# A gathered low-rank update: A's table copied in order through five banks, stores split over two queues, and TensorE adding x for the last tile and a half

### What is the reference?

```python
def _L0_cond_ref(x, A, B, adapter_ids):
    B_sel = B[adapter_ids]          # A: 8 x 1024 x 16, B: 8 x 16 x 1024
    A_sel = A[adapter_ids]
    Bx = jnp.einsum('bni,bri->bnr', x, B_sel)
    out = jnp.einsum('bnr,bor->bno', Bx, A_sel)
    return out * SCALING            # SCALING = 1.0
x = x + _L0_cond_ref(x, L0_cond_A, L0_cond_B, itok_B_3_7)
```

### What was edited?

Each copy of an A bank to `a_table` now walks its 512 columns in the order in which they are written, and reads PSUM with a stride (before, the other way round). The fifth of the eight banks goes to `bx_bank[1]`, so `down` of duo 1 waits for that copy; `a_pair(2)` and `a_pair(3)` stand earlier in TensorE's order. x comes in 13 loads in place of 15. The stores of tiles 0 to 11 are issued by ScalarE, at duos 5, 7 and 9, the others by SyncE in 13 stores. For tile 29 and the second half of tile 31, TensorE brings x into the PSUM bank by a product with the identity and sums the low-rank product on top; ScalarE copies the sum out. Tile 28, tile 30 and the first half of tile 31 stay with VectorE. The last duo's split is made ahead of the doubling and the addition of the duo before it.

```diff
@@ -26,7 +26,8 @@
     K_UP = 4 * RANK
     UNITS = 4
     B_UNITS = 2
-    A_BANKS = 4
+    A_BANKS = 5
+    A_BANK_OF = (0, 1, 2, 3, 4, 0, 1, 2)
     A_BY_ACT = (1, 3, 5)
     A_BY_DVE = (0, 2, 4, 6, 7)
     B_HOME, A_HOME, PARTS_HOME, TURNED_HOME = TILES - 1, TILES - 2, TILES - 4, TILES - 6
@@ -41,10 +42,10 @@
     rows = x.rearrange("s t d -> (s t) d").rearrange("(n p) d -> p n d", p=P)
     out_rows = out.rearrange("s t d -> (s t) d").rearrange("(n p) d -> p n d", p=P)
 
-    LOADS = [(t, t + 1) for t in range(6)] + [(t, t + 2) for t in range(6, 12, 2)]
-    LOADS += [(t, t + 4) for t in range(12, 24, 4)] + [(24, 26), (26, 30), (30, 32)]
-    STORES = ([(t, t + 4) for t in range(0, 12, 4)] + [(t, t + 2) for t in range(12, 24, 2)]
-              + [(t, t + 1) for t in range(24, TILES)])
+    LOADS = [(t, t + 1) for t in range(4)] + [(t, t + 2) for t in range(4, 10, 2)]
+    LOADS += [(t, t + 4) for t in range(10, 30, 4)] + [(30, 32)]
+    STORES_BY_ACT = {5: (0, 4), 7: (4, 8), 9: (8, 12)}
+    STORES = [(12, 16)] + [(t, t + 2) for t in range(16, 24, 2)] + [(t, t + 1) for t in range(24, TILES)]
     LOAD_OF = {tile: n for n, (first, end) in enumerate(LOADS) for tile in range(first, end)}
 
     ctx = ExitStack()
@@ -105,12 +106,16 @@
         parts_done = sem("parts_done")
         y_filled = sem("y_filled")
         y_drained = sem("y_drained")
+        sum_filled = sem("sum_filled")
+        sum_copied = sem("sum_copied")
 
         block = ctx.enter_context(nc.Block())
 
         def a_bank(a):
-            half = a % A_BANKS // 2
-            return y_banks[a % 2][:, half * BANK:(half + 1) * BANK]
+            n = A_BANK_OF[a]
+            if n == A_BANKS - 1:
+                return bx_bank[1][:, :]
+            return y_banks[n % 2][:, n // 2 * BANK:(n // 2 + 1) * BANK]
 
         def a_raw(split):
             size = PER_SPLIT * PER_ROW * RANK
@@ -122,10 +127,10 @@
                     .rearrange("p (l t r) -> p l t r", t=2, r=RANK)[:, :, part, :])
 
         def a_columns(a):
-            return a_table[:, a * BANK:(a + 1) * BANK].rearrange("k (i m) -> k m i", i=SQUARE)
+            return a_table[:, a * BANK:(a + 1) * BANK].rearrange("k (i m) -> k i m", i=SQUARE)
 
         def a_filled_columns(a):
-            return a_bank(a).rearrange("k (m i) -> k m i", i=SQUARE)
+            return a_bank(a).rearrange("k (m i) -> k i m", i=SQUARE)
 
         def own_tokens(duo, first_row, end_row):
             blocks = (bx_parts[duo % 2][first_row:end_row, :, :]
@@ -143,9 +148,16 @@
                     sp.wait_ge(a_rounded_done, PAIRS)
                 sp.dma_start(x_all[:, first:end, :], rows[:, first:end, :]).then_inc(x_loaded[n], 16)
             for first, end in STORES:
-                sp.wait_ge(y_drained, end)
+                if end <= TILES - 3:
+                    sp.wait_ge(y_drained, end)
+                elif end == TILES - 2:
+                    sp.wait_ge(sum_copied, HALVES)
+                else:
+                    sp.wait_ge(y_drained, first)
+                if end == TILES:
+                    sp.wait_ge(sum_copied, HALVES + 1)
                 sp.dma_start(out_rows[:, first:end, :], x_all[:, first:end, :]).then_inc(stored, 16)
-            sp.wait_ge(stored, 16 * len(STORES))
+            sp.wait_ge(stored, 16 * (len(STORES) + len(STORES_BY_ACT)))
 
         @block.gpsimd
         def _(pool):
@@ -221,7 +233,7 @@
                 if j == 0:
                     pe.wait_ge(twice_filled, PAIRS)
                 for e in range(2):
-                    before = 2 * j + e - A_BANKS
+                    before = A_BANK_OF[2 * j + e] if 2 * j + e >= A_BANKS else None
                     if before in A_BY_ACT:
                         pe.wait_ge(a_copied_act, A_BY_ACT.index(before) + 1)
                     if before in A_BY_DVE:
@@ -247,6 +259,8 @@
             def down(duo, first, end):
                 if first == 0:
                     pe.wait_ge(b_gathered, duo + 1)
+                    if duo == 1:
+                        pe.wait_ge(a_copied_dve, A_BY_DVE.index(A_BANKS - 1) + 1)
                 pe.wait_ge(t_copied, B_UNITS + UNITS * duo + (3 if end <= HALF else 4))
                 for c in range(first, end):
                     for k in range(DUO_SEQS):
@@ -286,18 +300,56 @@
                 if duo + 1 < DUOS:
                     transpose_unit(duo + 1, 0)
                     transpose_unit(duo + 1, 1)
+                if duo == 0:
+                    a_pair(2)
                 down(duo, 0, HALF)
                 if duo == 0:
-                    a_pair(2)
+                    a_pair(3)
                 if duo + 1 < DUOS:
                     transpose_unit(duo + 1, 2)
                     transpose_unit(duo + 1, 3)
-                if duo == 0:
-                    a_pair(3)
                 down(duo, HALF, CHUNKS)
-                if duo:
+                if 0 < duo < DUOS - 1:
                     up(duo - 1)
-            up(DUOS - 1)
+            def product(bank, duo, k, h, start, stop):
+                ranks = slice(h * K_UP, (h + 1) * K_UP)
+                return nc.tensor.matmul(bank, bx_parts[duo % 2][ranks, k, :], a_duo[duo % 2][ranks, k, :],
+                                        start=start, stop=stop)
+
+            def x_into(bank, tile, h):
+                nc.tensor.matmul(bank, ident[:, :], x_all[:, tile, :][:, h * BANK:(h + 1) * BANK],
+                                 start=True, stop=False)
+
+            before, end = DUOS - 2, DUOS - 1
+            for h in range(HALVES):
+                x_into(t_bank[h][:, :], TILES - 3, h)
+            pe.wait_ge(a_gathered, before + 1)
+            pe.wait_ge(parts_done, before + 1)
+            pe.wait_ge(y_drained, 2 * before - 1)
+            for s in range(PER_TILE):
+                for h in range(HALVES):
+                    last = product(y_banks[0][:, h * BANK:(h + 1) * BANK], before, s, h, s == 0, s == PER_TILE - 1)
+            last.then_inc(y_filled, 1)
+            for s in range(PER_TILE):
+                for h in range(HALVES):
+                    last = product(t_bank[h][:, :], before, PER_TILE + s, h, False, s == PER_TILE - 1)
+            last.then_inc(sum_filled, 1)
+
+            pe.wait_ge(a_gathered, end + 1)
+            pe.wait_ge(parts_done, end + 1)
+            pe.wait_ge(y_drained, 2 * before)
+            for s in range(PER_TILE):
+                for h in range(HALVES):
+                    last = product(y_banks[1][:, h * BANK:(h + 1) * BANK], end, s, h, s == 0, s == PER_TILE - 1)
+            last.then_inc(y_filled, 1)
+            pe.wait_ge(y_drained, 2 * before + 1)
+            for s in range(PER_TILE):
+                last = product(y_banks[0][:, 0:BANK], end, PER_TILE + s, 0, s == 0, s == PER_TILE - 1)
+            last.then_inc(y_filled, 1)
+            x_into(bx_bank[before % 2][:, :], TILES - 1, 1)
+            for s in range(PER_TILE):
+                last = product(bx_bank[before % 2][:, :], end, PER_TILE + s, 1, False, s == PER_TILE - 1)
+            last.then_inc(sum_filled, 1)
 
         @block.scalar
         def _(act):
@@ -346,11 +398,17 @@
                 copy_x(0, unit)
             copy_a(A_BY_ACT[0])
             for duo in range(DUOS):
+                if duo in STORES_BY_ACT:
+                    first, end = STORES_BY_ACT[duo]
+                    act.wait_ge(y_drained, end)
+                    act.dma_start(out_rows[:, first:end, :], x_all[:, first:end, :]).then_inc(stored, 16)
                 if duo + 1 < DUOS:
                     copy_x(duo + 1, 0)
                     copy_x(duo + 1, 1)
                 if duo == 0:
                     copy_a(A_BY_ACT[1])
+                if duo == DUOS - 1:
+                    split_high(duo)
                 if duo:
                     double_parts(duo - 1)
                 if duo + 1 < DUOS:
@@ -358,8 +416,16 @@
                     copy_x(duo + 1, 3)
                 if duo == 0:
                     copy_a(A_BY_ACT[2])
-                split_high(duo)
+                if duo + 1 < DUOS:
+                    split_high(duo)
             double_parts(DUOS - 1)
+            act.wait_ge(sum_filled, 1)
+            for h in range(HALVES):
+                nc.scalar.copy(x_all[:, TILES - 3, :][:, h * BANK:(h + 1) * BANK],
+                               t_bank[h][:, :]).then_inc(sum_copied, 1)
+            act.wait_ge(sum_filled, 2)
+            nc.scalar.copy(x_all[:, TILES - 1, :][:, BANK:D],
+                           bx_bank[(DUOS - 2) % 2][:, :]).then_inc(sum_copied, 1)
 
         @block.vector
         def _(dve):
@@ -402,12 +468,19 @@
                 nc.vector.tensor_tensor(here, product, here, ALU.add).then_inc(y_drained, 1)
 
             split_rest(0)
-            for duo in range(1, DUOS):
+            for duo in range(1, DUOS - 1):
                 add_x(duo - 1, 0)
                 split_rest(duo)
                 add_x(duo - 1, 1)
-            add_x(DUOS - 1, 0)
-            add_x(DUOS - 1, 1)
```

(9 more changed lines are left out.)

### What does the profiler show before the change?

The page is one execution under the profiler, slowest core; times in us unless marked ns, Lnnn a source line. Parts: engine busy times, 40 slices in busy tenths (PEclk is TensorE's granted clock), DMA queues, the critical chain, the costliest instruction groups (busy, mean ns, idle before and its releaser), DMA issues.

```text
span 90.5 us, 3576 instructions
## 1 busy us (share of the span) xinstructions
PE 78.2 (86%) x1445; PEld 60.2 (66%) x1445; DVE 62.7 (69%) x111; ACT 59.3 (66%) x152; POOL 62.8 (69%) x141
## 2 busy tenths in 40 slices
PE   3996999789999999999999999999999999662400
PEld 3994777668787878687878787877787777421100
DVE  0309998539595959586877869595949594999910
ACT  1329899967686959696969696959595858151000
POOL 6102991699999999989797979697959693630000
PEclk9999999999999999999999999999999999999655
DMA  2899999999999999999999999999999999989792
GB/s 23 314 411 415 413 407 409 402 415 411 397 409 411 402 411 406 400 411 406 407 413 413 415 422 409 413 424 407 418 416 411 418 418 411 382 322 411 284 409 94
DMA packets 9393, 34.82 MB, mean 385 GB/s; under 512 B 546, under 2 KB 1058, under 8 KB 9378
## 3 DMA queue, kind: packets, MB, share of 16 engines
q1 hardware_dynamic: 9232, 34.08, 94.3%
q10 hardware_dynamic: 146, 0.52, 1.5%
HBM read 17.83 MB, written 16.78 MB: 382 GB/s over the span
## 4 chain that ended last, share of the span: by engine, by line
PE 72%; DVE 8%; DMA 6%; ACT 4%; issue 2%; DVEq 1%; POOL 1%; POOLq 1%
PE t_bank L243 33%; PE y_banks L274 19%; PE bx_bank L254 18%; DMA x_all<-in_A 6%; DVE x_all L402 4%; DVE a_table L386 2%; DVE bx_parts L393 2%; PE y_banks L230 2%; ACT x_all L314 1%; DVEq L51 1%; ACT b_table L318 1%; POOL a_duo L186 1%; ACT bx_parts L309 1%; ACT x_t L326 1%; POOLq L162 0%
## 5 line engine op out<-in xcount | busy, mean ns | idle before, releaser
L402 DVE TENSOR_TENSOR x_all<-y_banks,x_all 128x1024 f32<-128x1024 f32 x32 | 39.1, 1224 | 15.8 <-PE y_banks L274 15.2
L326 ACT COPY x_t<-t_bank 128x512 f32<-128x512 f32 x64 | 34.6, 594 | 12.5 <-PE t_bank L243 11.9
L186 POOL CAST a_duo<-a_table 128x512 fp32r x64 | 36.6, 613 | 4.8 <-DVE a_table L386 2.7
L243 PE MATMUL t_bank<-ident,x_all 128*128 128x128 f32 x256 | 35.0, 280 | 1.4 <-ACT x_t L326 1.0
L243 PEld LDWEIGHTS t_bank<-ident,x_all 128*128 128x128 f32 x256 | 27.4, 141 | 8.7 <-issue 6.0
L176 POOL COPY b_duo<-b_table 128x256 f32 x64 | 22.8, 399 | 5.6 <-PE bx_bank L254 5.6
L274 PE MATMUL y_banks<-a_duo,bx_parts 64*128 64x512 f32 x128 | 19.9, 421 | 3.6 <-ACT bx_parts L309 3.2
L254 PE MATMUL bx_bank<-x_t,b_duo 128*32 128x64 f32 x1024 | 21.2, 222 | 0.2 <-issue 0.2
L254 PEld LDWEIGHTS bx_bank<-x_t,b_duo 128*32 128x32 f32 x1024 | 16.0, 109 | 5.8 <-issue 5.2
L274 PEld LDWEIGHTS y_banks<-a_duo,bx_parts 64*128 64x128 f32 x128 | 10.8, 184 | 7.7 <-issue 4.0
L393 DVE TENSOR_TENSOR bx_parts<-bx_bank,bx_parts 32x64 fp32r<-32x64 f32 x64 | 14.1, 220 | 1.1
(11 more groups left out here) (14 smaller groups left out, 8.9 us busy)
## 6 DMA issues: line engine op xcount, KB each, us to landing
x_all<-in_x SPq DMA_DIRECT2D x4, 2048.0 KB, 23.5
out_y<-x_all SPq DMA_DIRECT2D x3, 2048.0 KB, 21.5
out_y<-x_all SPq DMA_DIRECT2D x6, 1024.0 KB, 12.4
x_all<-in_x SPq DMA_DIRECT2D x5, 1024.0 KB, 17.0
out_y<-x_all SPq DMA_DIRECT2D x8, 512.0 KB, 4.2
x_all<-in_x SPq DMA_DIRECT2D x6, 512.0 KB, 8.0
x_all<-in_B ACTq DMA_DIRECT2D x1, 512.0 KB, 4.8
x_all<-in_A SPq DMA_DIRECT2D x1, 512.0 KB, 5.5
```

Of the source, the lines that this page charges most:

```text
L186: last = nc.gpsimd.tensor_copy(a_duo[duo % 2][:, k, :], a_table[:, bass.ds(adapters[k] * BANK, BANK)])
L243: last = nc.tensor.transpose(t_bank[unit % 2][:, c * P:(c + 1) * P], x_all[:, 2 * duo + tile, at:at + P], ident[:, :])
L326: nc.scalar.copy(x_t[duo % 2][:, half * HALF:(half + 1) * HALF, tile, :], t_bank[unit % 2][:, :].rearrange("p (c n) -> p c n", c=HALF)).th ...
L402: nc.vector.tensor_tensor(here, product, here, ALU.add).then_inc(y_drained, 1)
```

### How long did it take before?

| | before |
|---|---|
| median of three | 92.51 us (92.49 to 110.48) |
| the profiled execution: its time, its span | 92.36 us, 90.5 us |
| TensorE matmul busy | 78.2 us, 86% |
| VectorE busy | 62.7 us, 69% |
| ScalarE busy | 59.3 us, 66% |
| GpSimd busy | 62.8 us, 69% |
| moved by DMA | 34.82 MB, mean 385 GB/s |
| share of TensorE in the chain that ended last | 72% |

### What was expected?

It took TensorE and the DMA engines at 408 GB/s as two close limits, with the stores' drain fixing the end. From 92.5 us it took 0.6 for A's faster copies and added 0.1 for ScalarE's issues: 92.0 us, range 91.1 to 92.8.

### Faster or slower?

New time over old: 0.9954, so close to no change.

The kernel after takes 92.06 us in the median of 8 runs (91.86 to 92.31), the kernel before 92.50 us; the ratio is 0.9954, 95% interval [0.9937, 0.9971]. That is 0.44 us less, by measurement faster, by 2% the same. One of before's runs took 110.48 us and is left out of the comparison.

What follows compares the result with a forecast made beforehand.

Steps and rivals of the forecast that it cites:

- The ceiling: DMA holes in the closing stretches, 342 and 339 GB/s: filling them at 408 would give about 1.3 us at most.
- The front: Start of the kernel: A's copies shrink by about half, so TensorE idles less and everything behind comes 0.6 us earlier.
- The tail: Last four tiles: computation ends over 1 us earlier, but stores end at 87.8 us before and after, so no gain.
- The sum of 5.1 us of drain from tile 28's readiness: Last four stores: 1.28 us per tile at 408 GB/s, counted from 82.7 us, ending at 87.8.
- The transfers: Fewer loads, and stores issued by ScalarE: the same bytes move, and 0.1 us is lost to ScalarE's issues.
- the slower outcome by a full queue: ScalarE held about a microsecond at each of three 2 MB stores: 95 us; slower by over 2% got 0.05.

Runs made afterwards that it cites:

- the tail's part alone: Kernel before with only TensorE bringing x into PSUM for late tiles and the last duo's split made earlier: 92.22 us against 92.55, ratio 0.9969.
- front and tail together: The whole change without its new loads and stores, against the kernel before: 92.28 us, ratio 0.998 [0.9964, 0.9996].

### Why the time was right and the reasons only in part

**The time.** Predicted were 92.0 us, 0.5 below before; measured 92.06, 0.44 below, ratio 0.9954 [0.9937, 0.9971]. The core of the argument held: bytes, and not computation, set the end, so the computation may finish much earlier and give next to nothing. The last tile is ready 1.8 us earlier (84.57 us for 86.35), and SyncE waits 4.8 us for its last store in place of 3.4. That the parts of the prediction came to the right number was luck, as told below.

**The main cause.** The end is set by the slowest of the 16 DMA engines. By the pauses of the others and by its lag behind them it is busy from the first load to the last packet, or nearly so, with some 2.6 us more work than the mean (an estimate from windows of five traces). Most engines were through 1.1 us earlier after the change (87.6 us for 88.7), the slowest 0.27 us earlier (89.35 for 89.62). So what is left for the change is small: some 0.2 us of pauses that this engine had before, and some 0.2 us of a higher DMA rate, both estimates, against the measured 0.44. The test: one load of 0.52 MB that nobody waits for, landed at 63 us in the kernel after and at 49 us in the kernel before, raised the kernel after from 92.06 to 93.37 us and the kernel before from 92.48 to 93.63, the full 1.28 us that such a load takes or nearly that, though all engines together paused for 0.8 and 1.5 us on average behind 76 us. With 2.1 MB of early stores left out, in either kernel, all 16 engines ended within 0.2 us; the kernel before then took 90.82 us and the kernel after 91.9, with the computation setting the end and TensorE's pauses deciding between them, so this pair tests the cause only in part.

**The ceiling, missed in kind.** The prediction took the mean holes in the DMA stream of the tail, 342 and 339 GB/s where 408 flow, for 1.3 us that could be had. They are in the main pauses of the engines that are ahead. The one that sets the end had about 0.2 us of them, by the same estimate. Nor is 408 GB/s the ceiling: from 60 to 76 us the engines moved 415.

**The front, missed.** It expected 0.6 us from A's faster copies. The copies did shrink (1055 to 678 ns on VectorE, 1123 to 606 on ScalarE), but the first product came only 0.28 us earlier, at 18.60 us, and 0.14 of these only because A itself landed earlier in that execution (6.06 for 6.20 us). TensorE's idle time there was only in part a wait for A: after the change it still stands still 0.36 of the 4 us from 14 to 18. With the faster copies, the fifth bank and the earlier pairs alone the kernel took 92.41 us, ratio 1.0001 [0.9981, 1.0021], so they gave nothing. The term on which the whole predicted gain stood is not where the gain came from.

**The tail, missed.** It expected that tile 28, the first of the last four, comes later and that four stores behind it end where three did, so that the new order of the last two duos gives nothing. Measured from the start of the 14th duo's products, tile 28 did come later, at 6.4 us where it was 5.5, and the last tile 0.57 us earlier. But with the tail's part alone the kernel took 92.22 us, ratio 0.9969 [0.9951, 0.9986], a gain of 0.3 us. The sum of 5.1 us of drain from tile 28's readiness describes the engines that end first (81.45 + 1.0 + 5.1 = 87.6 us, with 1.0 us as an estimate of the way from issue to flow); the last one comes 1.75 us behind and doesn't follow it.

**The transfers, wrong sign, and small.** It expected the new loads and stores to move the same bytes in the same time and charged 0.1 us for ScalarE's issues. Those cost 378 to 410 ns each and held nobody up; the slower outcome by a full queue did not occur. With the new loads and stores alone the kernel took 92.28 us, ratio 0.9971 [0.9953, 0.9989]; the DMA engines moved 417 GB/s from 40 to 60 us where they moved 413, which is the likely reason. So the number was right by luck, by errors that cancelled: too much from the front, nothing from the tail, a small loss for a small gain.

**The parts don't add.** Front 0, tail 0.3, transfers 0.3 us; front and tail together 92.28 us, ratio 0.998 [0.9964, 0.9996], not more than the tail alone; all three 0.44. That fits the cause: once the slowest engine hardly pauses, a further gain in computation is worth nothing, and only a better rate of the transfers is. The intervals of these runs overlap, so they don't show it by themselves.

**What stays open.** Which engine is the slowest the profile does not show, and of what its extra work consists only in part. Instructions are fetched by the same 16 engines, in 11 packets of 16 KB that took 0.9 to 1.2 us each in the kernel before. Until the first of them (16.55 us) the engines ended each load of x within 0.8 us; in the load after it one engine was 1.75 us behind the first, and by 38 us four were more than 1 us behind. But at the last load (48.6 us) the slowest was only 1.4 us behind the mean of the 16, and where the other microsecond of this kernel's 2.4 us comes from stays open. Nor does the profile show why TensorE pauses: the 14th duo's products start at 75.1 us in two of ten traces (the kernel after, and the kernel before with 2.1 MB less) and at 75.9 to 76.7 us in the other eight, the kernel after with one load more among them (76.2). So the 0.93 us that TensorE won here can't be put down to the change: one kernel has it without the change, and one with the whole change lacks it. The pauses stand at the same places in the program, behind 25 of 32 matmuls of one `down` for example, and may follow the packets of 16 KB (six some 6 us apart from 42 to 74 us). The Trainium skill, "Runtime: NRT & Kernel Launch", section "Instruction fetch mechanics", says that instructions come in blocks of 16 KiB or 256 instructions and that crossing a block is mostly hidden. The block size agrees with these packets. That it is hidden agrees with the two traces in which TensorE hardly paused; the pauses of 0.15 and 0.42 us behind the same matmul in two others may be a crossing that wasn't, which no run isolated.

### What carries over to other kernels?

When the DMA engines run full for nearly the whole kernel, ask for the slowest engine and not for the mean: the holes of the mean rate in the tail are not time to be had. The quick test is to add one transfer far from the end that nobody waits for; if the time rises by its full length, further work on the computation's tail buys little, and only fewer bytes or a better rate will. Taking one away is less clear, as the computation may then set the end, as it did here. Time each part of a change alone, for a right total can stand on wrong terms.

### What did the runs show of the hardware that was not expected?

- The 16 DMA engines end up to 2.1 us apart on the same store of 0.52 MB (88.7 to 90.77 us, the kernel after with one load more), and within 0.2 us where 2.1 MB less had to be moved before it.
- A packet of 16 KB of instructions took 0.9 to 1.2 us in the kernel before. In all ten traces the engines end each load of x within 0.8 us of each other until the first such packet, and one engine is 1.6 to 2.0 us behind the first in the load after it.
- From 40 to 60 us the DMA engines move 416 to 417 GB/s in three kernels whose loads come in 13 pieces and whose first stores start on a second queue while loads still run, and 412 to 413 in six without. Which of the two does it was not separated.
- In eight of ten traces TensorE pauses for 0.9 to 1.8 us in sum, at places that repeat and in amounts that don't, with no wait of the program behind them that the profile shows; in two it hardly pauses.
